# A node-message kernel with eight semaphores in turn for its gathers in place of four

### What is the reference?

```python
def _rgcn_layer(h, src, dst, rel, basis, w_comp, loop_w, bias):
    W = jnp.einsum('rb,bio->rio', w_comp, basis)
    seg = dst.astype(jnp.int32) * N_REL + rel.astype(jnp.int32)
    agg = jax.ops.segment_sum(h[src], seg, num_segments=N_ENT * N_REL)
    agg = agg.reshape(N_ENT, N_REL, -1)
    msg = jnp.einsum('nri,rio->no', agg, W)
    out = msg + h @ loop_w + bias
    return jax.nn.relu(out)
h = _rgcn_layer(entity_emb, src, dst, rel_type, basis1, w_comp1, loop_w1, bias1)
h = _rgcn_layer(h, src, dst, rel_type, basis2, w_comp2, loop_w2, bias2)
...
x = _layernorm(x + h, axis=-1)
```

### What was edited?

The gathers take eight semaphores in turn in place of four, so a gather waits for the one of chunk c - 8. A function `landed` gives how much the layers before have added to each semaphore: 196 is not a multiple of eight, so the semaphores do not all get the same count. ScalarE, whose waits for gathers stand inside loops and need a fixed semaphore at each place, goes over four pairs in one loop body in place of two; its instructions and their order stay the same. The loops of the other engines are not changed.

```diff
--- before.py
+++ after.py
@@ -20,6 +20,7 @@
 
 CH = -(-E // P)
 U = 4
+AHEAD = 2 * U
 G = 2
 PAIRS = CH // 2
 TURNS = PAIRS // G
@@ -205,7 +206,7 @@
         same_w = sem("same_w")
         same_in = [sem(f"same_in{i}") for i in range(3)]
         zero_w = sem("zero_w")
-        gathered = [sem(f"gathered{u}") for u in range(U)]
+        gathered = [sem(f"gathered{u}") for u in range(AHEAD)]
 
         staged = sem("staged")
         coef_set = sem("coef_set")
@@ -255,6 +256,10 @@
 
             return 16 * (NBLK // NBUF + 1) * (l + 1)
 
+        def landed(u, l):
+
+            return 16 * l * len(range(u, CH, AHEAD))
+
         def put_total(u, l):
             return 16 * (l + 1) * (CH // SC)
 
@@ -511,13 +516,12 @@
                         pool.wait_ge(zero_w, 32)
                         pool.wait_ge(same_w, 32)
                         pool.wait_ge(setup_t, 2)
-                    if l * CH + c >= U:
-
-                        turn = l * TURNS + c // U
-                        pool.wait_ge(gathered[c % U], 16 * turn)
+                    if l or c >= AHEAD:
+
+                        pool.wait_ge(gathered[c % AHEAD], 16 * (c // AHEAD) + landed(c % AHEAD, l))
                     pool.indirect_dma_start(
                         out=sums[:, c, :], out_offset=None, in_=table[:, :],
-                        in_offset=bass.IndirectOffsetOnAxis(ap=src_i[:, c:c + 1], axis=0)).then_inc(gathered[c % U], 16)
+                        in_offset=bass.IndirectOffsetOnAxis(ap=src_i[:, c:c + 1], axis=0)).then_inc(gathered[c % AHEAD], 16)
                 if l == 0:
                     unsorted = pool.value_load(unsorted_i[0:1, 0:1], min_val=0, max_val=E)
                     pool.wait_ge(need_ok, 1)
@@ -840,10 +844,10 @@
 
         @block.scalar
         def _(act):
-            def stage_rows(p, u, k, turn16):
+            def stage_rows(l, q, i, p, k):
 
                 for j in range(2):
-                    wait(act, gathered[(2 * u + j) % U], turn16)
+                    wait(act, gathered[2 * i + j], q * 16 + (16 + landed(2 * i + j, l)))
                 wait(act, gt_made, k)
                 nc.scalar.copy(stage[:, :, :], sums[:, bass.ds(p * 2, 2), :]).then_inc(staged, 1)
 
@@ -895,10 +899,11 @@
                             wait(act, y_out[j // 2], t * 16)
                         move_y(h - 1, j // 2, j % 2 * Q)
 
-                def step_m(it, u, next_, a_, d_, dense=None, b_=True, l=l, K=K, H=H):
-
-                    p = it * G + u
-                    k = it * G + (K + u)
+                def step_m(q, i, next_, a_, d_, dense=None, b_=True, l=l, K=K, H=H):
+
+                    u = i % 2
+                    p = q * 4 + i
+                    k = q * 4 + (K + i)
                     if b_:
                         make_shares((u + 1) % 2, k - 1, 0)
                     if a_:
@@ -911,7 +916,7 @@
                         move_t(l, gT[:, u % 2, :, :], ps_g[:, 0:2, :])
                         move_t(l, gT_hi[:, u % 2, :, :], ps_g[:, 0:2, :]).then_inc(gt_moved, 1)
                     if d_:
-                        move_run(it * G + (u - LAG), k - LAG)
+                        move_run(q * 4 + (i - LAG), k - LAG)
                     if dense:
                         dense_half(*dense)
                     if b_:
@@ -919,8 +924,8 @@
                     if a_:
                         set_coef(l, p, u % 2, k)
                     if next_:
-                        it_ = it if u + 1 < G else it + 1
-                        stage_rows(it * G + (u + 1), (u + 1) % G, k + 1, it_ * 16 + (16 + 16 * l * TURNS))
+                        q_ = q if i < 3 else q + 1
+                        stage_rows(l, q_, (i + 1) % 4, q * 4 + (i + 1), k + 1)
 
                 def make_shares(s, k, half):
 
@@ -943,7 +948,7 @@
 
                 def mixed(q, first=False):
                     for i in range(4):
-                        step_m(q * 2 + i // 2, i % 2, True, True, not first, (q + DFIRST[l], i), not first or i > 0)
+                        step_m(q, i, True, True, not first, (q + DFIRST[l], i), not first or i > 0)
 
                 if l == 0:
                     act.dma_start(xin[:, 0, :, :], node_block(0, 0)).then_inc(x_in[0], 16)
@@ -960,7 +965,7 @@
                     dense_turn(0)
                     with act.Fori(1, DFIRST[1]) as t:
                         dense_turn(t)
-                stage_rows(0, 0, K, 16 + 16 * l * TURNS)
+                stage_rows(l, 0, 0, 0, K)
                 if l == 0:
                     act.wait_ge(vdone, 2)
                     for n in range(2):
@@ -981,13 +986,13 @@
                     act.wait_ge(y_out[0], y_total(0) - 16)
                     move_y(h, 0, 0)
                     move_y(h + 1, 0, Q, TAILQ - Q, TAIL)
-                with act.Fori(2 * MIXED[l], TURNS - 1) as it:
-                    for u in range(G):
-                        step_m(it, u, True, True, True)
-                for u in range(G):
-                    step_m(TURNS - 1, u, u < G - 1, True, True)
-                for m in range(LAG):
-                    step_m(TURNS + m // G, m % G, False, False, True, None, m < 1)
+                with act.Fori(MIXED[l], PAIRS // 4) as q:
+                    for i in range(4):
+                        step_m(q, i, True, True, True)
+                for i in range(2):
+                    step_m(PAIRS // 4, i, i < 1, True, True)
+                for i in range(2, 2 + LAG):
+                    step_m(PAIRS // 4 + i // 4, i % 4, False, False, True, None, i < 3)
 
 
             def std(k):
```

### What does the profiler show before the change?

The page is one execution under the profiler, slowest core; times in us unless marked ns, Lnnn a source line. Parts: engine busy times, 40 slices in busy tenths (PEclk is TensorE's granted clock), DMA queues, the critical chain, the costliest instruction groups (busy, mean ns, idle before and its releaser), DMA issues.

```text
span 1370.3 us, 33709 instructions
## 1 busy us (share of the span) xinstructions
PE 1108.6 (81%) x7262; PEld 977.1 (71%) x7262; DVE 1081.2 (79%) x3661; ACT 834.8 (61%) x2494; POOL 1004.3 (73%) x801
## 2 busy tenths in 40 slices
PE   3789999999999999977799999999999999200000
PEld 2778988988988988866688889889888888200000
DVE  3657777777777769943389888888799999996786
ACT  1356666666666665533366656656566666697788
POOL 4766777788888888888677777788888888888100
PEclk9899999999999999999999999999999999755555
DMA  6776544466667664579854544466664447799997
GB/s 161 247 255 208 176 148 155 144 143 131 127 127 142 127 122 36 82 155 259 280 178 146 154 149 145 144 147 128 122 149 48 42 54 212 196 351 360 397 422 298
DMA packets 123758, 242.15 MB, mean 177 GB/s; under 512 B 18610, under 2 KB 76592, under 8 KB 123056
## 3 DMA queue, kind: packets, MB, share of 16 engines
q1 hardware_dynamic: 48368, 180.69, 35.7%
q0 software_dynamic: 69856, 57.85, 29.6%
q10 hardware_dynamic: 5488, 3.15, 0.8%
HBM read 137.06 MB, written 104.56 MB: 176 GB/s over the span
## 4 chain that ended last, share of the span: by engine, by line
PE 69%; DMA 15%; POOL 6%; issue 4%; ACT 2%; DVE 2%; SPq 2%; POOLq 0%; DVEq 0%; ACTq 0%
PE ps_b L1137 12%; PE ps_b L1138 12%; PE ps_b L1141 12%; PE ps_y L1040 11%; POOL nodes L490 6%; DMA nodes<-store,put_i 6%; PE ps_m L1175 6%; PE ps_m L1174 6%; PE ps_x L1029 5%; DMA xin<-nodes 3%; PE ps_g L1158 3%; PE ps_g L1163 3%; DMA store<-nodes 3%; ACT store L1006 2%; DMA xin<-in_x 1%
## 5 line engine op out<-in xcount | busy, mean ns | idle before, releaser
L490 POOL DMA_INDIRECT nodes<-store,put_i x392 | 619.6, 1581 | 119.4 <-issue 96.0
L666 DVE SCALAR_TENSOR_TENSOR msg<-ps_b,coef_now,msg 128x128 f32<-128x128 f32 x1960 | 540.8, 343 | 122.2 <-ACT share L933 118.4
L933 ACT ACTIVATE share<-ps_b,coef_now 128x128 f32<-128x128 f32 x784 | 245.5, 364 | 372.9 <-PE ps_b L1141 368.7
L1137 PE MATMUL ps_b<-basis_hi,gT_hi 128*128 128x512 f32 x784 | 341.6, 436 | 0.0
L1138 PE MATMUL ps_b<-basis_lo,gT_hi 128*128 128x512 f32 x784 | 308.2, 393 | 0.0
L518 POOL DMA_INDIRECT store<-in_x,src_i x196 | 193.1, 985 | 83.7 <-issue 54.6
L1141 PE MATMUL ps_b<-basis_hi,gT_lo 128*128 128x512 f32 x784 | 242.8, 391 | 0.0
L518 POOL DMA_INDIRECT store<-nodes,src_i x196 | 186.6, 952 | 65.5 <-issue 62.2
L1040 PE MATMUL ps_y<-loop_w,xT 128*128 128x128 f32 x1560 | 214.5, 282 | 12.8 <-DVE yout L723 9.5
L1040 PEld LDWEIGHTS ps_y<-loop_w,xT 128*128 128x128 f32 x1560 | 194.9, 196 | 20.7 <-issue 17.6
L1141 PEld LDWEIGHTS ps_b<-basis_hi,gT_lo 128*128 128x128 f32 x784 | 147.4, 188 | 33.2
(11 more groups left out here) (96 smaller groups left out, 1255.3 us busy)
## 6 DMA issues: line engine op xcount, KB each, us to landing
nodes<-yout SPq DMA_DIRECT2D x96, 512.0 KB
store<-in_x SPq DMA_DIRECT2D x39, 640.0 KB, 17.9
store<-nodes SPq DMA_DIRECT2D x39, 640.0 KB, 16.9
out_rows<-store SPq DMA_DIRECT2D x39, 640.0 KB, 17.4
xin<-nodes SPq DMA_DIRECT2D x48, 512.0 KB
xin<-in_x SPq DMA_DIRECT2D x47, 512.0 KB
nodes<-store,put_i POOLq DMA_INDIRECT x392, 3.4
store<-same_d POOLq DMA_DIRECT2D x5, 1152.0 KB, 6.6
```

The costliest lines, as they stand in the source:

```text
L490: pool.indirect_dma_start(out=nodes[l][:, :], out_offset=bass.IndirectOffsetOnAxis(ap=put_i[:, c:c + 1], axis=0), in_=sums[:, c, :], in_of ...
L666: i = nc.vector.scalar_tensor_tensor(out=o, in0=y, scalar=cf, in1=sofar, op0=ALU.mult, op1=ALU.add)
L933: i = nc.scalar.activation(share[:, s, half, j, :], ps_b[half][:, j, NB // 2 - 1, :], ACT.Copy, scale=coef_now[:, s, j * NB + b:j * NB + b ...
L1137: nc.tensor.matmul(o[j], gT_hi[:, s, j, :], hi, start=True, stop=False)
```

### How fast was the old version?

| what | value |
|---|---|
| median of three runs | 1375.72 us |
| the profiled execution's own time | 1372.06 us |
| its span | 1370.3 us |
| granted TensorE clock, mean share of full | 0.923 |
| busy: TensorE, VectorE, GpSimd, ScalarE | 81%, 79%, 73%, 61% |
| gathers of layer 1, first and last start | 10.2 to 282.7 us |
| gathers of layer 2, first and last start | 654.9 to 900.8 us |
| scatters of both layers, first and last start | 283.9 to 1273.2 us |

### Faster or slower?

The kernel now needs 0.50% less time.

| what | before | after |
|---|---|---|
| median, 16 runs each | 1373.86 us (1369.4 to 1379.43) | 1367.73 us (1364.91 to 1370.17) |
| ratio after / before | | 0.9950, 95% interval 0.9940 to 0.9959 |
| the profiled execution's own time, its span | 1372.06, 1370.3 us | 1370.17, 1368.4 us |

The change is worth 6.1 us of 1373.9, and against the forecast of 3.9 us it is somewhat faster still. The forecast stood on a median of three runs, 1375.72 us; with 16 runs the kernel before took 1373.86, so 1.9 us of the distance between the forecast of 1371.8 us and the measured 1367.73 lie in that starting point. In a second set on another occasion the ratio was 0.9964 (0.9953 to 0.9976), 4.9 us.

A forecast was written before the change was run, and what follows sets the result against it. The closing stage starts when VectorE's scans, hanging on the TensorE, ScalarE and VectorE chain, are over; an earlier scatter helps only through the full DMA engines. 1375.7 less 3.9 (2.9 plus 1) gives 1371.8 us, range 1364 to 1378.

The forecast's parts named there:

- GpSimd runs without a pause, so what comes off its gathers moves everything behind them: GpSimd issues gathers and scatters without a pause from 10 to 1275 us; time off its gathers moves everything behind earlier.
- Some 20 us of the 24.6 us of waits come back: Gather waits, 21.3 us in layer 1 and 3.3 in layer 2: some 20 us back, last scatter that much earlier.
- Four more in flight cover about the longest wait: GpSimd's gathers: four more issues of about 1.25 us cover about 5 us, against a longest wait of 5.1 us.
- The scans don't get earlier, and an earlier scatter helps only through the DMA engines: Closing stage: VectorE's scans hang on an unshortened TensorE, ScalarE, VectorE chain; DMA engines are full about 1200 to 1345 us.
- The price: 20 us at the higher rate save 2.9 us, and 1 us more for the stretch ahead: Closing stage: 20 us at 422 in place of 361 GB/s save 2.9 us; fewer scatters in the stretch ahead, 1 us.
- ScalarE's longer loop bodies count for nothing: ScalarE's loops: longer bodies held for nothing, as ScalarE waits for TensorE in nearly every pair.
- The way to the other side, dense loads crowded by eight gathers in flight: Dense stages: some ten 512 KB loads lose 1 us each in TensorE's chain, 1382 us; slower by over 0.3%: 0.11.

The follow-up runs named there:

- loops alone: Kernel before with ScalarE's loops over four pairs but still four semaphores in turn for the gathers: 1372.67 us, ratio 0.9996 (0.9988 to 1.0005) to the kernel before.

### Why was the prediction close, and where it fell short?

The main cause of the measured outcome: with eight semaphores in turn no gather waits for an earlier one, GpSimd's single stream of gathers and scatters runs ahead by 17.1 us (19.7 in a second profiled execution), and the closing stage, which shares the DMA engines with the last scatters, gets rid of them earlier and takes 192.5 and 191.2 us for 194.7. That is 2.2 and 3.5 us of the 6.1 and 4.9 that the two sets of runs measured; the rest is not placed. The changed kernel with only its layer-1 scatters held by 14 us, so that GpSimd is on its old timetable again, took 1372.27 us, a ratio of 0.9991 (0.9978 to 1.0004), where the changed kernel beside it took 1368.51, 0.9964 (0.9953 to 0.9976).

**GpSimd runs without a pause, so what comes off its gathers moves everything behind them.** Right. The last scatter started at 1256.1 us for 1273.2.

**Some 20 us of the 24.6 us of waits come back.** The size was close, 17.1 and 19.7 us in two profiled executions, but the sum behind it left something out. The 24.6 us were 23 waits, and 0.3 us of each is the gap that stands between any two gathers; without it 17.7 us are left. In the second execution layer 1's stretch of gathers got 15.8 us shorter; the other 3.9 lie in layer 2's gathers (1.2), in the scatters and in the step from layer to layer. In the second layer the stretch of gathers took 246 us before and 246 and 245 after. That doesn't make eight semaphores idle there: with eight in the first layer and four in the second, the second layer's gathers, now starting at 638 us in place of 655, took 250.7 us, with 44 waits.

**Four more in flight cover about the longest wait.** Right. The longest wait of before, 5.09 us, came behind a load of 1,152 KB that GpSimd had issued; in the changed kernel no gather waits for an earlier one.

**The scans don't get earlier, and an earlier scatter helps only through the DMA engines.** Right for the closing stage. The first half is open: the last scan started at 1175.6 us before and at 1175.9 and 1173.5 in two executions of the changed kernel, and the SyncE queue still waited 42.0 us for a scan (42.5). The Trainium skill, in "DMA: Bandwidth & Descriptors", section "Queues, rings and completion order", says that each DMA engine takes turns between the queues that have work, a packet at a time; by that, two queues slow one another whoever issues them. This case's windows agree: 361 GB/s while GpSimd's scatters ran beside the SyncE queue's blocks, 422 GB/s without them. How much of the drop is the taking of turns, and how much the scatters' rows of 512 B, no run here separates. There is a second way, which the step left out: the SyncE queue waited outright for scatters to land, 3.6 us in four waits before and 0.3 and 0.9 us after. Since the engines moved 361 GB/s in that stretch all the same, it isn't shown to have cost time.

**The price: 20 us at the higher rate save 2.9 us, and 1 us more for the stretch ahead.** This is the step that fell short, as a term of the sum and not as a mechanism. The closing stage alone was priced well: from the last scan to the end it took 194.7 us before and 192.5 and 191.2 us in two profiled executions of the changed kernel, 2.9 us less in the mean. By the rates, the measured shifts of 17.1 and 19.7 us are worth 2.5 and 2.8 us, so it is in part luck that the forecast's 2.9 came out to the tenth. The whole kernel, however, gained 6.1 us in one set and 4.9 in another. The forecast also gave within 0.3% the better chance, 0.46 for 0.43, and it came out faster by 0.5% and 0.4%. Holding the second layer's scatters by 19 us, so that they end as late as before, took the ratio from 0.9950 and 0.9964 to 0.9987 (0.9975 to 0.9999), so 3 to 5 us hang on when they run. What then is left, 1 to 2 us, could be the dense stage of layer 2 near 600 to 686 us, the stretch before 284 us, or nothing; the run with layer 1's scatters held leaves 1.2 us with an interval that holds zero. Profiled executions of the same kernel start their last scan 2.4 us apart (1175.9 and 1173.5), so they can't place it. An estimate from the medians points to the first: a kernel's median less its closing stage, and less the 1.8 us by which a run is longer than its span, gives 1176.2 to 1177.4 us for the last scan of the three kernels in which the first layer's scatters end late (before, loops alone, layer 1 held), and 1173.7 to 1174.9 us for the four in which they end early. That is some 2 us ahead of the closing stage, for which the forecast had 1. As the closing stages come from one or two executions each, it stays open.

**ScalarE's longer loop bodies count for nothing.** Right: with them and four semaphores the kernel took 1372.67 us, a ratio of 0.9996 (0.9988 to 1.0005). Together with eight semaphores, but with GpSimd on its old timetable, it was 0.9991 (0.9978 to 1.0004).

**The way to the other side, dense loads crowded by eight gathers in flight.** It did not show. The first summed pair of layer 2 left ScalarE at 703.8 us before and at 703.8 and 703.3 us in two executions of the changed kernel, and the time fell by 5 to 6 us where this would have added 10.

### What carries over to other kernels?

When one engine's stream runs through the whole kernel, every short wait in it adds up to a shift of its last instruction. The worth of that shift is the price at the far end: here the read-back shares bandwidth with the last scatters, and 17 to 20 us of shift went with 5 to 6 us, of which the closing stage shows 2.2 to 3.5. From a list of waits, first take off the gap that stands before an instruction that waits for nothing. And waits that are few where a stage starts now can become many when it starts earlier: with four semaphores the second layer's gathers waited 8 times from 655 us on, and 44 times from 638 us on.

### What did the runs show of the hardware?

- Four gathers of 64 KB (128 rows of 512 B) behind a load of 1,152 KB in GpSimd's queue were not enough to keep GpSimd issuing; the fifth waited 5.09 us. Such loads took 6.3 to 10.1 us to land. With eight semaphores no gather waited.
- More gathers in flight did not make their issue on GpSimd slower: 981 to 999 ns in the mean in layer 1 in six executions with eight semaphores, 984 and 985 ns in two with four.
- While GpSimd's scatters ran beside the closing stage's loads and writes, the engines moved 360 to 361 GB/s (1225 to 1250 us), and without them 421 to 422 GB/s (1305 to 1345 us), the latter in the seven executions whose last scatter started by 1274 us.
- The time as a function of the last scatter is not one line. From 80 to 98 us behind the last scan the closing stage grew by 2.9 us; from 102 to 127 us behind it by 6.6 us. The rates would give 3.7 us for these 25 us; what makes the rest isn't shown.
